# Second tail of the first feed-forward, the second half's projections and the spread of the maxima, put elsewhere in the order of an attention layer

**Profile.** One profiled execution on the slowest core, in us unless ns is written; L12 is line 12 of the kernel. 1 busy time (PEld: TensorE's weight loads), 2 busy tenths in 40 slices (PEclk: granted clock), 3 DMA queues, 4 the chain that ended last, 5 costly groups with the idle time before them and its releaser, 6 DMA issues.

```text
span 356.2 us, 5257 instructions; the slowest of 8 cores (350.3 to 356.2 us)
## 1 busy us (share of the span) xinstructions
PE 302.3 (85%) x1928; PEld 243.7 (68%) x1928; DVE 196.8 (55%) x665; ACT 156.6 (44%) x248; POOL 104.7 (29%) x99
## 2 busy tenths in 40 slices
PE   0899999987499699796976989998979889979991
PEld 0489877787377577574864868886858667767781
DVE  1720102479877648838753768777731107562865
ACT  2344344600265568361301745524426465663760
POOL 2458300222316104540625102423147000610331
PEclk9999999999889699898555999999999999976996
DMA  7799600000000000014113113813730000000001
GB/s 200 224 213 275 128 3 3 0 2 0 2 0 0 1 2 0 0 26 90 34 20 69 21 18 76 149 31 61 159 100 0 2 2 0 0 0 2 0 29 31
DMA packets 40178, 17.58 MB, mean 49 GB/s; under 512 B 28788, under 2 KB 37080, under 8 KB 40152
## 3 DMA queue, kind: packets, MB, share of 16 engines
q1 hardware_dynamic: 35656, 10.08, 13.9%
q0 software_dynamic: 4208, 6.51, 8.1%
q10 hardware_dynamic: 288, 0.65, 0.6%
HBM read 12.09 MB, written 0.55 MB: 35 GB/s over the span
## 4 chain that ended last, share of the span: by engine, by line
PE 54%; DVE 21%; POOL 10%; issue 6%; ACT 4%; DMA 2%; POOLq 0%; ACTq 0%; DVEq 0%
PE ps L1094 6%; PE ps L437 4%; PE ps L91 4%; PE ps L1120 4%; PE ps L92 3%; PE ps L93 3%; DVE z L353 3%; PE ps L1101 3%; POOL rstd L278 3%; DVE ps L1223 3%; POOL hid_lo L793 3%; PE ps L1069 3%; DVE stats L259 2%; PE ps L698 2%; PE ps L697 2%
## 5 line engine op out<-in xcount | busy, mean ns | idle before, releaser
L1173 ACT ACTIVATE prob<-ps 128x512 f32<-128x512 f32 (+2 forms) x64 | 35.6, 559 | 42.5 <-PE ps L1101 41.0
L697 PE MATMUL ps<-hid_hi,h 128*128 128x512 f32 x128 | 53.0, 414 | 1.1 <-POOL hid_lo L793 1.0
L278 POOL TENSOR_TENSOR rstd<-rstd,minus_half 128x4 f32<-128x4 f32 x18 | 18.6, 1036 | 116.6 <-DVE rstd L265 116.6
L698 PE MATMUL ps<-hid_lo,h 128*128 128x512 f32 x128 | 52.2, 408 | 0.0
L1223 DVE CUSTOM_DVE_ANT_0 ps<-ps,bias_q 128x224 f32<-128x224 f32 (+6 forms) x128 | 43.6, 397 | 11.7 <-PE ps L1069 11.4
L1069 PE MATMUL ps<-kcat,q_apart 128*128 128x224 f32 (+6 forms) x128 | 28.2, 319 | 5.1 <-DMA q_apart<-qcat 2.8
L759 ACT ACTIVATE hid_hi<-ps,ff_scale 128x512 fp32r<-128x512 f32 x32 | 22.3, 696 | 21.4 <-PE ps L698 21.2
L793 POOL TENSOR_TENSOR hid_lo<-gelu,hid_hi 128x512 fp32r<-128x512 f32 x16 | 20.6, 1314 | 37.4 <-ACT gelu L763 37.4
L697 PEld LDWEIGHTS ps<-hid_hi,h 128*128 128x128 f32 x128 | 25.2, 197 | 9.3 <-POOL hid_lo L793 2.8
L1101 PEld LDWEIGHTS ps<-qcat,k_apart 128*128 128x128 f32 x152 | 26.5, 190 | 5.1
L385 PE MATMUL ps<-ident,xn 128*128 128x128 f32 x32 | 9.0, 375 | 24.2 <-DVE xn L284 19.6
(11 more groups left out here) (161 smaller groups left out, 689.1 us busy)
## 6 DMA issues: line engine op xcount, KB each, us to landing
h<-in_L_h1t POOLq DMA_DIRECT2D x2, 1024.0 KB, 13.1
h<-in_L_h2t POOLq DMA_DIRECT2D x2, 1024.0 KB, 14.1
q_apart<-qcat SPq DMA_DIRECT2D x32, 64.0 KB, 2.2
k_apart<-kcat SPq DMA_DIRECT2D x16, 88.0 KB, 2.8
bias_k_lo_raw<-bias_by_distance SPq DMA_DIRECT2D x2, 512.0 KB, 12.2
k_apart<-kcat SPq DMA_DIRECT2D x16, 64.0 KB, 2.1
wk_raw<-in_L_WK ACTq DMA_DIRECT2D x1, 512.0 KB, 3.7
x<-in_x SPq DMA_DIRECT2D x2, 256.0 KB, 6.0
```

Of the source, the lines that this page charges most:

```text
L278: nc.gpsimd.tensor_tensor(rstd[:, cols], rstd[:, cols], minus_half[:, :], ALU.pow).then_inc(rstd_ready, 1)
L697: pe.matmul(ps[:, bank, :], w[:, k, o * P:(o + 1) * P], hid_hi[i][src][:, k, :], start=(k == 0), stop=False)
L698: return pe.matmul(ps[:, bank, :], w[:, k, o * P:(o + 1) * P], hid_lo[i][src][:, k, :], start=False, stop=(k == NB - 1))
L1173: nc.scalar.activation(prob[:, k % SLOTS, cols], ps[:, ring_bank(step), cols], ACT.Exp).then_inc(prob_ready, 1)
```

**Timings so far.**

| what | value |
|---|---|
| time, median of 3 (lowest to highest) | 358.31 us (356.24 to 359.07) |
| the profiled execution: its own time, its span on the slowest core | 358.04 us, 356.2 us |
| spans of the eight cores | 350.3 to 356.2 us |
| granted TensorE clock, mean of each core | 0.911 to 0.937 |
| busy in the span: PE, PEld, DVE, ACT, POOL | 85%, 68%, 55%, 44%, 29% |
| chain that ended last: PE, DVE, POOL, issue | 54%, 21%, 10%, 6% |

**Reference program.**

```
x = x + layernorm(linear_attention(layernorm(x)))      # 16 heads of 64
x = x + layernorm(ffn0(layernorm(x)))                  # "FF0"
x = x + layernorm(local_attention(layernorm(x)))       # "WA": the change acts here
x = x + layernorm(ffn1(layernorm(x)))                  # "FF1"

def local_attention(x):                                # 1024 tokens, 16 heads of 8
    q, k, v = split(x @ Wqkv.T + bqkv)
    s = q . k[n - offset] / sqrt(8) + pos_bias         # offsets 0..64, 96, 128, 192
    out = softmax(s) @ v                               # needs the maximum of each row of s
    return out * sigmoid(x @ Wgate.T + bgate) @ Wout.T + bout
```

**Change tried.** The tail and the turn of the second half of FF0 move from before the first round to its first third, and all projections of the second half behind them. The third and fourth groups' projections of the first half move back. GpSimd's spread becomes a step of its own, right behind "negate", where it was part of "place"; "place" of the first turn comes earlier, that of the second is set at 0.1. The transfers of the first two turns' keys come behind the second turn's queries. The prob steps of a round go through two column blocks with two head pairs and then the other two pairs, where they went through four pairs for each block. Two of the four early projections get other PSUM banks, and the first maxima wait for two of them instead of four.

```diff
--- before.py
+++ after.py
@@ -839,28 +839,29 @@
 
             def at(time, *step):
                 timed.append((time, len(timed), step))
-            for c, g, time in ((0, 2, -0.72), (0, 3, -0.5), (1, 0, 0.05), (1, 1, 0.3), (1, 2, 0.95), (1, 3, 1.2)):
+            for c, g, time in ((0, 2, -0.5), (0, 3, 0.0), (1, 0, 0.46), (1, 1, 0.66), (1, 2, 1.0), (1, 3, 1.2)):
                 at(time, "cat", c, KEY, g)
-                at(time + 0.1, "cat", c, QUERY, g)
+                at(time + 0.08, "cat", c, QUERY, g)
             for c, time in ((0, -0.4), (1, 1.3)):
                 for b in range(len(V_WINDOWS)):
                     at(time + 0.1 * b, "v", c, b)
             at(-0.35, "gate", 0)
-            at(-0.02, "gate", 1)
+            at(0.85, "gate", 1)
             for k in range(TAIL):
-                at((-0.6, -0.45, -0.3, -0.2)[k], "tail", FF0, 1, k)
-            at(-0.1, "turn", WA, 1)
+                at((0.03, 0.08, 0.15, 0.25)[k], "tail", FF0, 1, k)
+            at(0.32, "turn", WA, 1)
             for n in range(len(TURNS)):
                 r, begin = n // 2, 0.44 * n - 1.02
-                at(max(begin - 0.3, -1.1 + 0.01 * n), "part", QUERY, n)
-                at(max(r - 0.96, -0.9) + 0.01 * n, "part", KEY, n)
+                at(max(begin - 0.3, -1.1 + 0.01 * n, 0.56 if n == 4 else -2), "part", QUERY, n)
+                at(max(r - 0.96, -0.7) + 0.01 * n, "part", KEY, n)
                 for u in range(QBANKS):
                     at(begin + 0.4 * u / QBANKS, "top", n, u)
                 at(begin + 0.41, "negate", n)
-                at(begin + 0.52 if n else -0.31, "place", n)
-                at(begin + 0.6 if n else -0.22, "settle", n)
+                at(begin + 0.42, "spread", n)
+                at(0.1 if n == 1 else begin + 0.52, "place", n)
+                at(0.18 if n == 1 else begin + 0.6, "settle", n)
             for n in range(len(ROUNDS)):
-                for k, (u, p) in enumerate((u, p) for u in range(U) for p in range(4)):
+                for k, (u, p) in enumerate((u + b, 2 * h + p) for u in range(0, U, 2) for h in range(2) for b in range(2) for p in range(2)):
                     at(n + k / 16, "prob", n, u, p)
                 for u in range(1, U, 2):
                     at(n + (4 * u + 6.5) / 16, "weigh", n, u)
@@ -911,7 +912,7 @@
         RING_AT = {s: k for k, s in enumerate(RING)}
         SCORES, PV, TR = 3, 6, 7
 
-        EARLY_BANKS = (0, 2, 7, 0)
+        EARLY_BANKS = (0, 2, 5, 3)
 
         def ring_bank(step):
             return EARLY_BANKS[RING_AT[step]] if step in EARLY_CATS else SCORES + RING_AT[step] % 3
@@ -1004,7 +1005,7 @@
                 nc.gpsimd.memset(f32(q_apart[k][:, :, :]), 0.0).then_inc(q_cleared, 1)
                 if k == 1:
                     nc.gpsimd.memset(vhalf, 0.0).then_inc(v_fixed, 1)
-            elif step[0] == "place":
+            elif step[0] == "spread":
 
                 n = step[1]
                 pool.wait_ge(negtop_ready, n + 1)
@@ -1062,7 +1063,7 @@
                 if k >= 3:
                     pe.wait_ge(top_taken, 2 * (k - 2))
                 else:
-                    pe.wait_ge(cat_ready, len(EARLY_CATS))
+                    pe.wait_ge(cat_ready, 2)
                 for s in range(2):
                     m = (c * QBANKS + u) * 2 + s
                     lo, cols = keys_of(m)
@@ -1118,7 +1119,7 @@
                     for k, (j, queries, part) in enumerate(BLOCKS[c][bank]):
                         for p in range(4):
                             mm = pe.matmul(ps[32 * p:32 * p + VCOLS, PV, queries], vhalf[:, j, 4 * gg + p, :],
-                                           prob[:, (8 * m + 4 * (bank - u + 1) + p) % SLOTS, part],
+                                           prob[:, (8 * m + p // 2 * 4 + (bank - u + 1) * 2 + p % 2) % SLOTS, part],
                                            start=(bank == 0 and k == 0), stop=(bank == U - 1), skip_group_check=True)
                 mm.then_inc(pv_mm, 1)
             elif what == "back":
@@ -1168,7 +1169,7 @@
                 _, r, u, p = step
                 k, cols = PROB_AT[step], slice(0, width(ROUNDS[r][0], u))
                 act.wait_ge(probs_mm, k + 1)
-                if k >= SLOTS and p == 0:
+                if k >= SLOTS and k % 4 == 0:
                     act.wait_ge(pv_mm, (k - SLOTS) // 8 + 1)
                 nc.scalar.activation(prob[:, k % SLOTS, cols], ps[:, ring_bank(step), cols], ACT.Exp).then_inc(prob_ready, 1)
             elif what == "collect":
```

**Predicted.** The prediction took TensorE to be bound by order, the gain by idle time and lost clock: 7 + 5 - 3 = 9 us, written as 358.3 - 9.3 = 349 us, range 343 to 357 us.

**Outcome.** Change in run time: -0.72%.

| what | before | after |
|---|---|---|
| time, median of 20 | 358.01 us | 355.60 us |
| ratio of the two, 95% interval | 1 | 0.9928 (0.9907 to 0.9950) |
| the profiled execution: its time, its span | 358.04, 356.2 us | 355.87, 354.0 us |
| PE, DVE, ACT, POOL busy | 85%, 55%, 44%, 29% | 83%, 56%, 45%, 30% |

A forecast was written before the change was run, and what follows sets the result against it.

The forecast's parts named there:

- the order of the work, and no engine, bounded the start of the attention: From 160 to 200 us TensorE was taken as bound by order, not by its own work or any one engine.
- the first scores begin some 15 us earlier: Round 0's first scores, at 194.74 us behind the second half's turn and tail, should start some 15 us earlier.
- 7 of 9.3 idle us come back: Of TensorE's 9.3 us idle between 160 and 200 us, 7 us were expected back.
- sending the second turn's queries ahead removes the 2.79 us wait for them: Sending the second turn's queries ahead of the keys was to remove TensorE's 2.79 us wait for that transfer.
- the tail's close steps cost 3 us: VectorE waits twice for GpSimd's 3.14 us and more, the second turn's settle behind it; 3 us taken off the gain.
- 5 us come back from the clock: TensorE's 16.1 us of work from 170 to 190 us ran at clock 0.50; 5 of at most 8 us expected back.

**Why the prediction was wrong.**

The main cause of the measured outcome: of the whole change, moving the tail of the first feed-forward (its second half's layer norm and residual and the next layer norm, in steps that alternate between VectorE and GpSimd) into the first round costs 1.3%, and eats most of what the other parts bring. With the four tail steps alone put back, the kernel took 0.9796 of the time before (0.9749 to 0.9844), where the full change took 0.9928 (0.9907 to 0.9950); at the time before, 358.0 us, that is 350.7 against 355.4 us. In the traces TensorE's idle time in the attention goes from 18.6 us to 14.9 us by it, and its work at the granted clock of 0.50 from 21.8 to 18.1 us.

- **That the order of the work, and no engine, bounded the start of the attention** fits the runs. In all ten kernels the attention's length less TensorE's idle time less half of its work at the clock of 0.50 is 100.6 to 101.9 us, while the length itself, by the order alone, runs from 125.8 to 137.7 us.
- **That the first scores begin some 15 us earlier** was nearly right: 24.6 us behind the feed-forward instead of 36.5, 12 us. But the prediction took this for the gain. With only the tail put back the scores are as early and the kernel 1.3% faster; with the tail, the turn (the transposes of the tail's result), the second gate and all projections put back they come 7 us later and it is still 0.6% faster than the change. In these runs, how early the first scores come does not decide the time.
- **That 7 of 9.3 idle us come back** is the step that failed. Over the whole attention idle time went from 17.9 to 18.6 us, and from 160 to 200 us on the slowest core from 9.3 to 10.9, so none came back: the holes ahead of the first scores closed, and one of 6.55 us opened at the fifth scores. These wait for the second turn's settle (VectorE adds the maxima to the queries), which stands in VectorE's order behind a tail step that waits for GpSimd.
- **That sending the second turn's queries ahead removes the 2.79 us wait for them** was right for that wait. But in the profile of the change TensorE waits for the transfers of the first, third and fifth turn's queries instead, 4.2 us in all; ahead of the first turn it had waited for VectorE before, 1.75 us.
- **That the tail's close steps cost 3 us** named this very mechanism and undersized it. VectorE stood 3.74 us, but another 1.4 us of the tail's arithmetic and two maxima stood between this wait and the settle, and TensorE stood for all of it, 6.55 us. VectorE's second wait, for the turn, took 2.62 us. Nor is the one hole the price: with the second tail step set later it was gone, the kernel took 0.9902 (0.9866 to 0.9939), no clear gain, and other waits of up to 3.4 us made up for it (idle time 19.4 us). With the second settle ahead of the whole tail instead, the kernel was slower than before, 1.0105. What fits all of these, though no run shows it by itself, is that in the first round the tail's chain across VectorE and GpSimd has no slack. In its old place the chain has it: with the tail alone put back, GpSimd stands idle for 10 us ahead of the first spread and the tail behind it, and the tail is done 10.8 us before the turn, at its new place, begins without a wait (core 3).
- **That 5 us come back from the clock** was too high: work at the clock of 0.50 fell from 24.6 to 21.8 us, a gain of 1.4. During the 6.55 us hole the clock falls to 0.50 again (0.67 in the window of 190 to 200 us on core 7, 0.65 in that of 200 to 205). The Trainium skill, page "TensorE: Matmul & The Clock Gate", section "HAM oscillation — how this bites in real kernels", describes the pattern, a matmul loop whose waits send the clock back down each time; the trace agrees with it here, with 0.50 throughout the window of 194 to 203 us, in and behind the hole, and 1.00 in that of 204 to 206.
- **What the prediction left out** is where the gain came from. GpSimd's spread (it lays the negated maxima out over the tokens) as a step of its own, alone on the kernel before, gave 0.9865 (0.9815 to 0.9915), 1.35% or 4.8 us: the first spread used to stand on GpSimd behind 6 us of the tail although its input was ready, with steps of TensorE and VectorE behind it. The forecast gave this part of the diff no price at all. The later projections of the first half are worth 0.7% with the tail moved (0.9996 to 0.9928, intervals apart) and about as much with it in place (0.9868 to 0.9809, where the intervals overlap a little). The transfers' order, the first place, the order of the scores and the banks show nothing clear of noise together: with the spread and all of them kept and the tail, the turn, the second gate and all projections put back the time was 0.9868.

The forecast's own sum has a slip besides: 7 + 5 - 3 is 9, and 9.3 was subtracted. It changes nothing.

As a path from before to the change: -1.35% for the spread, -0.6% for the first half's projections, -0.1% (not clear of noise) for the turn, second gate and second half's projections with the tail in place, +1.3% for the tail; together -0.7%. Each step is the difference of two measured kernels, so that they add up by construction, and along another path they have other sizes: with the tail in its old place and the second half's projections late, the turn alone, put back ahead of the first round, costs 2% (1.0003 against 0.9796). The parts were timed on different chips, each against the kernel before on the same chip.

Left open: of these 2%, the trace gives 3.6 us to TensorE's idle time and 3.1 us to its clock, as means over the cores; why the clock falls so much more there than with the tail alone back is not shown.

**What to carry to other kernels.**

When a chain is moved off the way of one step, price it where it lands: list which instructions stand behind each of its waits on every engine there, and compare with the slack that it had. A helper engine's small step that is tied to another engine's later step (here GpSimd's spread to TensorE's place, the matmul that puts the maxima into position) is worth freeing first: here it alone gave 1.35%, and the whole change 0.7%. The Trainium skill, page "Perfetto Trace Analysis", section "Optimization Strategies", advises to go for the engines that hold TensorE up when it idles; these runs agree as to the chain, but taking away the longest single wait of the trace, 6.5 us, brought no clear gain, so it is the sum of idle time and of what the clock costs over the stage that has to be compared.

**What the runs showed of the hardware.**

The clock was worth as much as the waits. With the spread alone made its own step, TensorE's idle time did not change (17.9 us), and the attention was still 3.8 us shorter (131.1 to 127.3), all of it through the clock: the work at 0.50 fell from 24.6 to 16.8 us, and half of that difference is 3.9 us. And the granted clock of one program differs between cores that run the same instructions: with the change, cores 0, 3, 4 and 7 did 17.7 to 18.3 us of work at half clock and needed 128.7 to 129.3 us for the attention, cores 1, 2, 5 and 6 did 22.6 to 27.8 us and needed 131.6 to 132.8. The slowest core's time depends on this and on when it starts: core 6, of the worse group, began the attention at 157.7 us and had a span of 353.9 us; core 7, of the better one, began at 161.2 and was the slowest with 354.0.
